# Two of three bf16 pieces of V*w1 spread through DRAM instead of by TensorE, in a mixture-of-experts kernel

**Trace summary.** How to read it: one execution, slowest core, us unless ns; L and a number is a source line. 1 busy time by engine, 2 the same in 40 slices (tenths; PEclk the granted TensorE clock), 3 DMA queues, 4 the chain that set the end, 5 groups by cost and what they waited for, 6 DMA issues and landing times.

```text
span 132.6 us, 2597 instructions
## 1 busy us (share of the span) xinstructions
PE 112.2 (85%) x842; PEld 81.9 (62%) x842; DVE 63.9 (48%) x134; ACT 48.9 (37%) x86; POOL 61.9 (47%) x65
## 2 busy tenths in 40 slices
PE   0597788988997899999999999999999999998000
PEld 0223367543334686666888888888888888886000
DVE  2400124969663443578524242424246760699971
ACT  4000013336906354666636555555135544000000
POOL 8400000428887777874000477300077777757830
PEclk9999998699999999999999999999999999999755
DMA  3999999989401033797999997734228888867762
GB/s 74 358 407 417 412 399 406 404 286 388 187 23 33 21 109 99 187 180 186 250 259 354 370 273 208 220 121 158 79 66 224 260 251 262 264 167 230 202 181 85
DMA packets 23500, 30.03 MB, mean 226 GB/s; under 512 B 7488, under 2 KB 18752, under 8 KB 23488
## 3 DMA queue, kind: packets, MB, share of 16 engines
q1 hardware_dynamic: 13520, 16.13, 36.5%
q0 software_dynamic: 2736, 6.79, 19.1%
q10 hardware_dynamic: 7232, 6.95, 15.7%
HBM read 17.54 MB, written 11.08 MB: 216 GB/s over the span
## 4 chain that ended last, share of the span: by engine, by line
PE 64%; DMA 15%; SPq 5%; POOL 4%; issue 3%; DVE 3%; ACT 2%; POOLq 1%; ACTq 0%; DVEq 0%
PE y_ps L632 35%; DMA x_cols<-xT_dram 10%; PE z_ps L619 5%; PE z_ps L621 5%; POOL fin L389 4%; PE z_ps L551 4%; PE sh_ps L490 3%; DMA expert_rows<-y_sb 3%; SPq L306 3%; DMA fin<-expert_rows,slot_i 2%; PE y_ps L481 2%; PE sh_ps L504 1%; PE route_ps L504 1%; PE y_ps L462 1%; SPq L310 1%
## 5 line engine op out<-in xcount | busy, mean ns | idle before, releaser
L632 PE MATMUL y_ps<-wdec_region,squares 128*128 x212 | 51.3, 386 | 0.0
L389 POOL DMA_INDIRECT fin<-expert_rows,slot_i x32 | 31.0, 968 | 35.0 <-DMA expert_rows<-y_sb 26.2
L632 PEld LDWEIGHTS y_ps<-wdec_region,squares 128*128 128x128 f32 x212 | 38.3, 190 | 4.4 <-issue 0.2
L900 DVE SCALAR_TENSOR_TENSOR squares<-z_ps,relus 128x512 f32<-128x512 f32 (+1 forms) x27 | 18.4, 680 | 29.9 <-ACT relus L717 29.9
L378 POOL DMA_INDIRECT t_sorted<-t_pieces,slot_i x24 | 24.8, 1031 | 9.6 <-issue 7.0
L724 ACT ACTIVATE y_sb<-y_ps 128x512 f32<-128x512 f32 (+1 forms) x27 | 15.9, 589 | 18.1 <-PE y_ps L632 18.0
L717 ACT ACTIVATE relus<-z_ps 128x512 f32<-128x512 f32 (+1 forms) x27 | 15.9, 590 | 14.8 <-ACT y_sb L724 9.0
L619 PE MATMUL z_ps<-xt,w_major 96*128 96x128 bf16 x106 | 16.2, 221 | 1.2 <-ACT xt L709 0.8
L621 PE MATMUL z_ps<-xt,w_minor 128*128 128x128 bf16 x106 | 16.0, 219 | 0.0
L417 PE MATMUL sh_ps<-wdec_region,mu_sb 128*32 128x257 f32 x120 | 9.5, 446 | 6.1 <-DVE mu_sb L763 4.7
L619 PEld LDWEIGHTS z_ps<-xt,w_major 96*128 x106 | 10.2, 98 | 6.1 <-issue 5.0
(11 more groups left out here) (127 smaller groups left out, 109.2 us busy)
## 6 DMA issues: line engine op xcount, KB each, us to landing
expert_rows<-y_sb ACTq DMA_DIRECT2D x25, 256.0 KB, 3.6
wdec_region<-wdec_dram SPq DMA_DIRECT2D x7, 514.0 KB, 7.2
x_cols<-xT_dram SPq DMA_DIRECT2D x4, 512.0 KB, 11.4
w_sb<-w_dram SPq DMA_DIRECT2D x4, 512.0 KB, 13.9
w_sb<-xrows_dram SPq DMA_DIRECT2D x8, 256.0 KB, 4.8
out_dram<-fin SPq DMA_DIRECT2D x16, 128.0 KB, 2.7
wdec_region<-w_dram POOLq DMA_DIRECT2D x2, 512.0 KB, 5.5
wdec_region<-w_dram SPq DMA_DIRECT2D x2, 512.0 KB, 6.6
```

Of the source, the lines that this page charges most:

```text
L389: nc.gpsimd.indirect_dma_start(out=fin[:, j, c, :], out_offset=None, in_=y_dram[g], in_offset=bass.IndirectOffsetOnAxis(ap=slot_i[:, c, j: ...
L632: last = mm(y_ps[:, n % 2, t * D:(t + 1) * D], squares[:, n % HRING, t, k * P:(k + 1) * P], w2_in[:, bass.ds(e, 1), k * D:(k + 1) * D].rea ...
L900: stt(squares[:, n % HRING, 0:count, :], z_ps[:, at_:at_ + count, 0:KD * P], 0.0, relus[:, n % 2, 0:count, :], ALU.max, ALU.mult).then_inc ...
```

**Starting point.**

| | us |
|---|---|
| median of 3 runs | 137.04 (135.25 to 137.1) |
| profiled execution, its own time | 134.44 |
| its span in the profile | 132.6 |
| TensorE matmul busy | 112.2 (85%) |
| GpSimd busy | 61.9 |
| VectorE busy | 63.9 |
| ScalarE busy | 48.9 |
| span on the chain that ended last: TensorE, DMA | 64%, 15% |

**Reference program.**

```python
U = (mu @ W_dec + b_dec).reshape(B, 257, 30)
param = einsum('bik,kj->bij', U, V)                 # weight and bias
h = einsum('bsd,bde->bse', x, param[:, :-1]) + param[:, -1][:, None]
logits = einsum('btd,ed->bte', h, gate_w)
idx = top_k(logits + lb_bias, 2)
w = sigmoid(logits at idx); w = w / (sum(w) + 1e-6)
hidden = square(relu(einsum('nd,ehd->neh', h, w1)))
expert_out = einsum('neh,edh->ned', hidden, w2)
shared = square(relu(h @ cfc.T)) @ cproj.T
out = x + sum over the two chosen experts of w * expert_out + shared
```

**Patch.** Middle and last piece are no longer spread by TensorE and copied by ScalarE and VectorE. SyncE writes both from `wp` to DRAM and loads them into the lanes of `wb` with four DMAs. The four banks of dispatched rows are copied by ScalarE (0, 2) and VectorE (1, 3) instead of ScalarE alone. The x rows and the shared w2 are loaded ahead of the loop, in four parts instead of eight. TensorE does the second layer of pair 0 ahead of the first layer of pair 2. The clearing of the third group's rows in DRAM comes behind the new DMAs in SyncE's order.

```diff
-SHARED_LOAD_AT = 8
-XROWS_PARTS = 8
+XROWS_PARTS = 4
+MINOR_LOADS = 4
...
+    vw_dram = nc.dram_tensor("vw_pieces", (2, VG, LANE, VWR * H), BF16, kind="Internal").ap()
...  SyncE, behind the w2 loads
+            def write_piece(n, i):
+                sp.dma_start(vw_dram[n].rearrange("g k x -> (g k) x"), wp[:, i, :]).then_inc(vw_written[n], 16)
+
+            def load_lane(n, l):
+                sp.dma_start(wb[l * LANE:(l + 1) * LANE, :, :].rearrange("k (g r) h -> k g (r h)", r=VWR),
+                             vw_dram[n].rearrange("g k x -> k g x")).then_inc(w_minor_loaded, 16)
+
+            sp.wait_ge(vw_mid, 1)
+            write_piece(0, 1)
+            sp.wait_ge(vw_lo, 1)
+            write_piece(1, 2)
+            sp.wait_ge(vw_written[0], 16)
+            for l in range(3):
+                load_lane(0, l)
+            sp.wait_ge(vw_written[1], 16)
+            load_lane(1, 3)
             sp.wait_ge(xs_zero, 1)
             sp.wait_ge(w2_loaded, 16 * (W2_PARTS - W2_EARLY))
             sp.dma_start(sorted_dram[2].rearrange("(p t) k -> p t k", p=P), xs[:, G_TILES[1]:NX, :]).then_inc(cleared[2], 16)
+
+            sp.wait_ge(vw_done, W1_PARTS)
+            sp.wait_ge(w_minor_loaded, 16 * MINOR_LOADS)
+            for i in range(XROWS_PARTS):
+                part = slice(i * J // XROWS_PARTS, (i + 1) * J // XROWS_PARTS)
+                sp.dma_start(acc[:, part, :], xrows[part].rearrange("j p d -> p j d")).then_inc(xrows_loaded, 16)
+            sp.dma_start(w2_shared[:, :], w2[E]).then_inc(shared_w2_loaded, 16)
...  and no longer in SyncE's loop
-                if n == SHARED_LOAD_AT:
-                    sp.dma_start(w2_shared[:, :], w2[E]).then_inc(shared_w2_loaded, 16)
-                if 0 <= n - SHARED_LOAD_AT < XROWS_PARTS:
-                    part = slice((n - SHARED_LOAD_AT) * J // XROWS_PARTS, (n - SHARED_LOAD_AT + 1) * J // XROWS_PARTS)
-                    sp.dma_start(acc[:, part, :], xrows[part].rearrange("j p d -> p j d")).then_inc(xrows_loaded, 16)
...  TensorE
-            def spread_mid_lo(g):
-                pe.wait_ge(wa_copied, g + 1)
-                mm(turn_ps[g][0:HI_ROWS, :], spread16[:, g, 0:3, :].rearrange("p l k -> p (l k)"), wp[:, 1, :],
-                   start=True, stop=True)
-                mm(turn_ps[g][HI_ROWS:P, :], spread16[:, g, 3, :], wp[:, 2, :], start=True, stop=True)\
-                    .then_inc(wb_spread, 1)
...
-            pe.wait_ge(vw_mid, 1)
-            pe.wait_ge(vw_lo, 1)
-            for g in range(VG):
-                spread_mid_lo(g)
...  first_layer
-                    pe.wait_ge(wb_copied_act, VG // 2)
-                    pe.wait_ge(wb_copied_dve, VG // 2)
+                    pe.wait_ge(w_minor_loaded, 16 * MINOR_LOADS)
                 if n < 2:
-                    pe.wait_ge(xt_copied, 2 * n + 2)
+                    pe.wait_ge(xt_copied_act, n + 1)
+                    pe.wait_ge(xt_copied_dve, n + 1)
...  the loop over pairs
+                if n == 0:
+                    pe.wait_ge(w2_early_loaded, 16 * W2_EARLY)
+                    pe.wait_ge(w2_loaded, 16 * (W2_PARTS - W2_EARLY))
+                    second_layer(n)
                 if n + 2 < NP:
...
                     first_layer(n + 2)
-                if n == 0:
-                    pe.wait_ge(w2_early_loaded, 16 * W2_EARLY)
-                    pe.wait_ge(w2_loaded, 16 * (W2_PARTS - W2_EARLY))
-                second_layer(n)
+                if n > 0:
+                    second_layer(n)
...  ScalarE
-            for g in range(VG // 2):
-                act.wait_ge(wb_spread, g + 1)
-                copy(wb[:, g * VWR:(g + 1) * VWR, :].rearrange("p r h -> p (r h)"), turn_ps[g], ACT.Copy).then_inc(wb_copied_act, 1)
...
-            for q in range(NQA):
+            for q in range(0, NQA, 2):
                 copy_xt(q)
...  VectorE
-            for g in range(VG // 2, VG):
-                dve.wait_ge(wb_spread, g + 1)
-                nc.vector.tensor_copy(wb[:, g * VWR:(g + 1) * VWR, :].rearrange("p r h -> p (r h)"), turn_ps[g])\
-                    .then_inc(wb_copied_dve, 1)
             dve.wait_ge(picked_ready, 1)
             step(number_slots(G_J[2]))
             number_slots(G_J[0]).then_inc(slots_ready, 1)
+            for q in range(1, NQA, 2):
+                g, t0, n = XQ[q]
+                dve.wait_ge(dispatched, q + 1)
+                nc.vector.tensor_copy(xt[:, t0 * P:(t0 + n) * P], z_ps[:, q, 0:n * P]).then_inc(xt_copied_dve, 1)
```

More of the change, by code:

```diff
@@ L195, in build_moe @@
         wa_spread = sem("wa_spread")
-        wb_spread = sem("wb_spread")
         wa_copied = sem("wa_copied")
-        wb_copied_act = sem("wb_copied_act")
-        wb_copied_dve = sem("wb_copied_dve")
+        vw_written = [sem(f"vw_written{i}") for i in range(2)]
+        w_minor_loaded = sem("w_minor_loaded")
         scattered = [sem(f"scattered{g}") for g in range(GROUPS)]
@@ L242, in build_moe @@
         sh_square = sem("sh_square")
-        xt_copied = sem("xt_copied")
+        xt_copied_act = sem("xt_copied_act")
+        xt_copied_dve = sem("xt_copied_dve")
         relu_done = sem("relu_done")
@@ L708, in copy_xt @@
                 act.wait_ge(dispatched, q + 1)
-                copy(xt[:, t0 * P:(t0 + n) * P], z_ps[:, q, 0:n * P], ACT.Copy).then_inc(xt_copied, 1)
+                copy(xt[:, t0 * P:(t0 + n) * P], z_ps[:, q, 0:n * P], ACT.Copy).then_inc(xt_copied_act, 1)
             def relu(n):
```

**Estimate beforehand.** TensorE's chain, without idle time from first expert pair to tail, was taken as the bound. Earlier start (1.6 to 1.9 us) and order (0.5) summed to 2.3, less 0.2: 134.9 us against 137.04, range 133.4 to 136.8.

**Outcome.** The edit saved 1.2% of the run time.

Twenty executions of each gave 135.62 us (133.25 to 137.44) with the change and 135.97 us (135.0 to 139.16) before. The executions of either kernel spread over some 4 us, so the comparison uses only those counted as undisturbed, for the changed kernel the eight of twenty up to 135.19 us: ratio 0.9883, 95% interval 0.9839 to 0.9927, 1.2% or 1.6 us faster. The medians of all twenty differ by only 0.35 us, so the gain is less sure than the interval says. The profiled execution of the changed kernel took 134.33 us, its span 132.5 us (before: 134.44 and 132.6), so this pair of profiles differs by almost nothing. It must be read stage by stage.

A forecast was written before the change was run, and what follows sets the result against it.

The forecast's parts named there:

- The spreading, 2.5 us, goes, and the bank copies take 0.4 us less.: Ahead of the loop: spreading on TensorE (33.99 to 36.53, 2.5 us) leaves the chain; two-engine bank copies save 0.4 us.
- The trip through DRAM ends last instead, first layer near 39.0.: Before the loop: writes land about 35, last load near 38.9; first layer near 39.0, not 40.6, gaining 1.6 to 1.9 us.
- The second layer of the first pair ahead is worth 0.5 us.: Early in the loop: that layer starts at 43.28, not 44.55, pair two's weight loads hidden under it; 0.5 us net.
- The x rows may delay the sorted loads; 0.2 us off.: In the loop: x rows, 2 MB, moving during GpSimd's scatters may delay sorted loads from 52.55; TensorE might wait, 0.2 us.

**Why the prediction was right, and where it was not.**

**The outcome and its main cause.** I forecast 134.9 us, within 133.4 to 136.8, a gain of 2.1 us from a median of 137.04; 135.62 us was measured against 135.97 for the kernel before, at a ratio of 0.9883 (1.6 us). The main cause of the gain is that the loop, which TensorE fills without idle time, starts earlier because spreading two pieces has left TensorE's path: 39.08 against 40.84 us in the two profiles, with 62.3 us from the shared product (the product of the shared expert's weights, early in the loop) to the end of the loop in both. The gain is small because the clock falls behind the wait that the change makes: 8.89 us from the loop's start to the shared product, where the same code at full clock needs 7.4. By terms of the two profiles: 1.76 (start) + 0.53 (order) - 1.47 (clock) = 0.82 us, and 0.84 us is what the loop's end shows (110.24 against 111.08 us). So start and order came as forecast, and that the total came near has luck in it: a term of 1.5 us was missing, and the 137.04 us that the forecast set out from were 1.1 us above the median of twenty.

**"The spreading, 2.5 us, goes, and the bank copies take 0.4 us less."** Right: the dispatch was over at 37.3 us, before at 40.1, and the two banks that the first layer waits for were copied by 37.7, before by 40.6. With the spreading put back alone the loop started at 41.17 us, as VectorE's copies of w_minor stood ahead of its bank; the 0.4 us is there only when the spreading is gone.

**"The trip through DRAM ends last instead, first layer near 39.0."** Right in the first profile: I put the write's landing at 35 and the last load's at 38.9, and it has 34.5 and 38.87. The second number has luck in it: I had the last load issued by 36.7 and landing in 2.2 us, the time of a 256 KB store on another queue, and it was issued at 35.81 and took 3.06 us for 128 KB. What I missed is how far it moves: over six traces with the trip behind the w2 loads the loop started between 38.70 and 40.66 us. I took one end of the w2 loads, 34.1 us, from one execution. When the kernel was run again, the write, issued 0.15 us later, landed 1.6 us later, and the loop started at 40.66. With the w2 loads put behind the trip the write took 1.8 us and the loop started at 38.03. That each DMA engine takes up the descriptors of one ring in order is what the Trainium skill says in "DMA: Bandwidth & Descriptors", section "Queues, rings and completion order"; the traces agree with it (2.3 to 4.8 us behind the w2 loads, 1.8 us without), though they don't rule out that the loads held the write up by filling the engines.

**"The second layer of the first pair ahead is worth 0.5 us."** Right: 7.95 us from the loop's start to the shared product with the old order, 7.38 to 7.43 with the new one, in traces at full clock; with the old order put back into the changed kernel, at a like clock, 9.23 against 8.89.

**"The x rows may delay the sorted loads; 0.2 us off."** The term was not needed in the changed kernel: the first sorted load was issued at 52.23, before at 52.55, and TensorE waited for none. The mechanism shows elsewhere: with the w2 loads behind the trip the x rows went later, the last scatter took 5.12 us to land, the sorted loads were issued at 55.26 us and TensorE waited 1.0 us for them. The nearness of that limit shows too: with the x rows back in the loop the loop kept its full clock, the shared product came at 46.13 us (47.97 in the changed kernel), and 0.8 us was lost again where the first sorted tiles are used.

**The term that was missing.** The sum had no price for TensorE's own idle time. It went from 0.79 to 1.78 us ahead of the loop, and the granted clock then fell to 0.50, and the second layer of the first pair took 3.45 us where it takes 1.99 at full clock. In traces this is shown from both sides: with seven matmuls of no use put into the changed kernel's wait the clock stayed at 1.00 in the loop in both profiles taken, and the kernel before, held for 2.18 us at the same place, fell to 0.50 and took 9.83 us from the loop's start to the shared product, not 7.95. The Trainium skill has the two levels, and the lower one after idle time, in "TensorE: Matmul & The Clock Gate", "Part 1: The HAM clock gate"; the traces agree on both.

**What stays open.** The measured gain is not firm. A second comparison gave the unchanged changed kernel 1.0063 (0.9994 to 1.0132), and with the spreading put back the ratio was 1.0047 (0.9979 to 1.0115), no different. So that the missing spreading makes the gain is shown by the start of the loop (41.17 us with it, 38.70 to 40.66 without), not by the times. The profile of the second comparison explains a late start (40.66) and a long half-clock stretch (2.7 us of it, 10.15 - 7.4), but one profile is not the distribution. The mean granted clock of each execution says something of it: it was 0.965 in the changed kernel's profile, 0.973 and 0.977 in the two profiles that stayed at 1.00 from 16 us to the end of the loop. Of 26 executions of the changed kernel none was above 0.965, of 43 of the kernel before in the later comparisons 8 were at 0.974 or more, and with the wait filled 3 of 10 at 0.972 or more, the other seven at 0.961 or less. So by estimate each execution of the changed kernel had a stretch at half clock ahead of the loop's end, and the filling did not keep one away in most; a mean does not say whether it lay in the first pairs or at 18 to 26 us. The last gather landed in 3.25 us before, and in 3.42 to 4.61 us in later profiles, 4.07 with the kernel before held, so the change is not what makes it longer; what does is open.

**What to carry to other kernels.**

When work leaves a busy engine and a DMA round trip takes its place, price the round trip by the transfers that are still under way ahead of it, over several executions, and price the idle time that it gives TensorE as well as its length. If an idle time ahead of a long matmul phase can't be closed, a few matmuls of no use may pay: here seven of them, 1.5 us in a wait, gave back the 1.5 us of the half clock in the profile. What they gave in time rests on few executions: ratios to the kernel before of 0.9861 from two and 0.9766 from three. Moving the transfers that stood ahead only helps if their own users can wait; here w2 and the sorted loads became the next waits, and the time stayed.

**What the runs showed of the hardware.**

- How little idle time was enough. Across ten traces, a wait of 1.39, 1.52, 1.78, 2.18 or 3.21 us ahead of the loop was followed by a granted clock of 0.50 in the first pairs, each time; waits of 0, 0.61, 0.79 and 1.0 us there were not. But the length of the wait is not all: with the w2 loads behind the trip a wait of 1.01 us at 57 to 58 us, in the middle of the loop, was followed by 0.50 from 59 to 63 us, and waits of 0.61 and 1.06 us at 38 and 41 us in the same trace were not. The stretch cost 1.3 us behind 1.52 us, 1.5 behind 1.78, 1.9 behind 2.18 and 2.7 behind 3.21 us, but also 2.7 us behind 1.39 us with the spreading back (10.16 - 7.4), so its cost does not follow the wait's length.
- The same stretch moves. In the traces of the kernel before, of the order back and of the x rows in the loop, the clock was at 0.50 for some us between 18 and 26 us, ahead of the dispatch.
- The same 128 KB write to DRAM, issued within 0.2 us of the same time (31.11 to 31.30), landed in 3.4 us, 4.8 us and 4.2 us behind 1 MB of w2 loads, and in 1.8 us with these loads moved behind it.
